# Scores and group products in column tiles of 32: eight products of 64x32 in place of two of 64x128

**Trace summary.** The page is one execution under the profiler, slowest core; times in us unless marked ns, Lnnn a source line. Parts: engine busy times, 40 slices in busy tenths (PEclk is TensorE's granted clock), DMA queues, the critical chain, the costliest instruction groups (busy, mean ns, idle before and its releaser), DMA issues.

```text
span 1334.7 us, 20415 instructions
## 1 busy us (share of the span) xinstructions
PE 1192.9 (89%) x7888; PEld 375.6 (28%) x7888; DVE 674.3 (51%) x1209; ACT 1124.5 (84%) x1345; POOL 133.7 (10%) x152
## 2 busy tenths in 40 slices
PE   0876799999999999999999999999999999868794
PEld 0442122222222222222222222222222223346563
DVE  5675444455444544443344444343333443598987
ACT  2463799999999999999999999999999998647572
POOL 3233000001000100000000000000000011130113
PEclk9997799999999999999999999999999999989897
DMA  5123111111111111101100000000011000000003
GB/s 183 40 72 85 32 32 32 32 32 34 32 32 32 34 32 31 32 26 27 33 29 29 28 25 24 25 25 25 24 30 32 29 8 1 1 1 1 1 17 110
DMA packets 32668, 45.03 MB, mean 34 GB/s; under 512 B 5121, under 2 KB 24697, under 8 KB 32571
## 3 DMA queue, kind: packets, MB, share of 16 engines
q1 hardware_dynamic: 32571, 43.73, 11.1%
HBM read 31.00 MB, written 12.58 MB: 33 GB/s over the span
## 4 chain that ended last, share of the span: by engine, by line
PE 41%; ACT 24%; issue 19%; DVE 13%; POOL 1%; DMA 1%; SPq 0%; ACTq 0%; DVEq 0%; POOLq 0%
ACT work L584 22%; PE ps L1392 17%; PE ps L1379 11%; PE ps L1220 4%; PE ps L1227 3%; DVE stats L704 3%; PE ps L1295 2%; PE ps L1273 2%; DVE work L1113 1%; PE ps L1400 1%; DVE v_sb L1074 1%; DVE y_sb L1074 1%; DVE v_sb L961 1%; POOL k_three L349 1%; DVE group_max L881 1%
## 5 line engine op out<-in xcount | busy, mean ns | idle before, releaser
L584 ACT ACTIVATE work<-ps 128x1024 f32<-128x1024 f32 x1024 | 972.1, 1023 | 55.8 <-PE ps L1379 52.1
L1392 PE MATMUL ps<-work,v_head 128*32 128x512 f32 x4096 | 548.0, 607 | 0.5 <-ACT work L584 0.5
L1379 PE MATMUL ps<-q_three,k_three 64*128 64x512 f16 x2048 | 397.1, 387 | 38.8 <-ACT work L584 23.8
L881 DVE TENSOR_REDUCE group_max<-ps 128x2 f32<-128x1024 f32 x256 | 312.9, 1225 | 203.3 <-PE ps L1273 203.3
L1379 PEld LDWEIGHTS ps<-q_three,k_three 64*128 64x128 f16 x2048 | 98.1, 93 | 611.8 <-ACT work L584 506.5
L1392 PEld LDWEIGHTS ps<-work,v_head 128*32 128x32 f32 x4096 | 80.7, 108 | 130.7 <-issue 119.6
L970 DVE COPY oT<-ps 128x512 f32<-128x512 f32 x32 | 22.1, 691 | 184.1 <-PE ps L1392 184.1
L1273 PE MATMUL ps<-group_sums,q_three 48*128 48x512 f16 x512 | 99.7, 387 | 9.5 <-DMA q_three<-q_parts 6.0
L1213 PE MATMUL ps<-ident_sb,token 128*128 128x128 f32 x168 | 25.8, 304 | 58.8 <-DVE token L802 42.7
L377 POOL TENSOR_TENSOR v_head<-v_sb,one_col 128x256 f32<-128x256 f32 x32 | 19.6, 614 | 554.4 <-PE ps L1392 554.4
L888 DVE TENSOR_SCALAR shift_row<-ps 16x128 f16<-16x128 f32 x32 | 8.9, 279 | 81.2 <-PE ps L1280 81.2
(11 more groups left out here) (166 smaller groups left out, 864.0 us busy)
## 6 DMA issues: line engine op xcount, KB each, us to landing
k_three<-k_parts SPq DMA_DIRECT2D x62, 128.0 KB
q_three<-q_parts SPq DMA_DIRECT2D x62, 128.0 KB
x_sb<-in_x SPq DMA_DIRECT2D x8, 512.0 KB, 8.7
out<-y_sb SPq DMA_DIRECT2D x8, 512.0 KB, 2.9
k_three<-k_parts SPq DMA_DIRECT2D x62, 64.0 KB
q_parts<-parts SPq DMA_DIRECT2D x16, 240.0 KB, 5.8
k_parts<-parts SPq DMA_DIRECT2D x16, 240.0 KB, 5.7
k_three<-k_parts SPq DMA_DIRECT2D x62, 60.0 KB
```

Source lines behind the costliest of these rows:

```text
L584: nc.scalar.activation(probs[:, (g * KB + kb) % PROBS, :].rearrange("p (f a q) -> p f a q", f=2, a=2)[:, :, half, :], ps[:, half * 2:half ...
L881: nc.vector.tensor_reduce(group_max[:, g % 2, :, pair], ps[:, bank:bank + 2, :], AX_X, ALU.max).then_inc(s_gmax, 1)
L1379: last = nc.tensor.matmul(ps[:, half * 2 + n, :], kT[g % 3][rows, kb * P:(kb + 1) * P], qT[g % 3][rows, half * CT:(half + 1) * CT], start= ...
L1392: last = nc.tensor.matmul(ps[c * VW:(c + 1) * VW, 6 + g % 2, :], v_head[:, g % 2, kb, :], probs[:, (g * KB + kb) % PROBS, c * CT:(c + 1) * ...
```

**Old kernel.**

- time, median of 3 runs: 1336.19 us (1332.15 to 1336.5)
- the profiled execution's own time: 1336.52 us
- its span in the trace: 1334.7 us
- TensorE matmul busy: 1192.9 us, 89% of the span, 7888 instructions
- TensorE weight load busy: 375.6 us, 28%
- ScalarE busy: 1124.5 us, 84%
- VectorE busy: 674.3 us, 51%
- chain that ended last, by engine: PE 41%, ACT 24%, issue 19%, DVE 13%

**Task.**

```python
def attention(x, Wq, Wk, Wv, Wo):                 # x: (2, 2048, 256), 16 heads
    v = log_map(mu, x)
    q, k = proj_h(v @ Wq.T), proj_h(v @ Wk.T)     # (2, 16, 2048, 16): sqrt(1 + |space|^2 + EPS), space
    vv = heads(v @ Wv.T)
    sc = (-einsum('bhqi,bhki->bhqk', q[..., :1], k[..., :1])
          + einsum('bhqc,bhkc->bhqk', q[..., 1:], k[..., 1:])) / 16 ** 0.5
    out = einsum('bhqk,bhkc->bhqc', softmax(sc), vv)
    return project(exp_map(mu, out @ Wo.T))

x = x + layernorm(attention(layernorm(x), Wq, Wk, Wv, Wo))
x = x + layernorm(ffn(layernorm(x), W_r, W_k, W_v, mu_r, mu_k))
```

**Change tried.** Each of the two matmuls of `scores` and of `pair_scores` is split along its columns of weights into four of 32 columns, which write 32 partitions of PSUM each. `VW` is 32 and `P` is 128. The moving data of the four parts are the same, and the sums, the banks and the semaphores stay as they are.

```diff
@@ pair_scores
-                for half in range(2):
-                    row = half * HALF
-                    last = nc.tensor.matmul(ps[:, bank + half, :],
-                                            qT[g % 3][row:row + GROUP_ROWS, pair * P:(pair + 1) * P],
-                                            group_sums[row:row + GROUP_ROWS, g % 2, :], start=True, stop=True)
+                for part in range(P // VW):
+                    for half in range(2):
+                        row, first = half * HALF, pair * P + part * VW
+                        last = nc.tensor.matmul(ps[part * VW:(part + 1) * VW, bank + half, :],
+                                                qT[g % 3][row:row + GROUP_ROWS, first:first + VW],
+                                                group_sums[row:row + GROUP_ROWS, g % 2, :], start=True, stop=True)
                 last.then_inc(s_gps, 1)
@@ scores
-                for n in range(2):
-                    rows = slice(n * HALF, (n + 1) * HALF)
-                    last = nc.tensor.matmul(ps[:, half * 2 + n, :], kT[g % 3][rows, kb * P:(kb + 1) * P],
-                                            qT[g % 3][rows, half * CT:(half + 1) * CT], start=True, stop=True)
+                for part in range(P // VW):
+                    for n in range(2):
+                        rows, first = slice(n * HALF, (n + 1) * HALF), kb * P + part * VW
+                        last = nc.tensor.matmul(ps[part * VW:(part + 1) * VW, half * 2 + n, :],
+                                                kT[g % 3][rows, first:first + VW],
+                                                qT[g % 3][rows, half * CT:(half + 1) * CT], start=True, stop=True)
                 last.then_inc(s_scores, 1)
```

**Predicted.** It took ScalarE's exponential as the pace in attention, but TensorE where the second batch's projections are mixed in. Saving 15 us there and giving back 1 us made 1336 - 14 = 1322 us, range 1288 to 1372.

**Effect.** The kernel now needs 1.4% more time.

The changed kernel takes 1352.78 us (median of 4 runs, 1352.58 to 1352.88) against 1336.32 us of the kernel before in the same comparison: 1.0137 times as long, with a 95% interval of 1.0113 to 1.0161. It is slower by 16.5 us. Executions over 1.5% longer than the fastest of the same kernel are left out of every time on this page; they are three of the six of the kernel before with its weighting cut.

What follows compares the result with a forecast made beforehand.

Steps and rivals of the forecast that it cites:

- If equal column widths let the loads start early, 0.10 us is saved in each period: Scores to weighting, TensorE-bound stretch: early loads save 0.10 us per 1.95 us period, some 154 periods in 300 us, 15 us.
- a change of shape costs about 0.1 us: Scores to weighting: changing the tile's shape took 0.32 us, against about 0.22 us from scores to group product; this might be removed.
- Nothing is to be had there: Attention heads, 700 to 1000 us: ScalarE, active 296.19 of 300 us, sets the pace, so no gain is possible.
- the 1 us set aside for longer starts: Whole kernel: the longer starts of the added products give back 1 us of the saving.
- I expect the eight to run at the same time: Each scores or group pair: eight matmuls run together, so a pair still holds TensorE for about 0.22 us.
- The way named for the other side: Pairs, later heads too: tiles start one after another, 0.25 us lost in each of 157 periods, about 1375 us; slower 0.38.

**Why the prediction was wrong.**

**The main cause.** The change took 16.5 us because every scores pair finishes later, on a path that was already closed into a loop: exponential, scores of the next block, weighting, scores of the block after, and the exponentials of these. With eight products of 64x32 in place of two of 64x128, the exponential starts 481 ns after the first product of its scores instead of 431 ns, and the weighting 339 ns after the scores instead of 319 ns. A turn of the loop, two blocks of keys, takes 3807 instead of 3743 ns; 256 turns make 16.4 us. Of the 50 ns, 20 are the later start of the last product (23 ns after the first instead of 3); 30 lie between the last product's start and the exponential.

The Trainium skill, "TensorE: Matmul & The Clock Gate", Part 3, gives a pack of tiles about 4 ns for each tile after the first. An estimate by it is 24 ns for six more tiles; the traces have 20 ns here.

The Trainium skill, "TensorE: Matmul & The Clock Gate", Part 3, puts the semaphore tail of a pack at 25 ns, plus 4.7 ns a tile, plus 26.3 ns an increment. An estimate by it is 28 ns more with eight products than with two, and 9 more with four. The traces have 30 ns with eight, near the estimate, and 24 ns with four products of 64x64, which is not. The 30 ns are measured; what makes them is open.

**"If equal column widths let the loads start early, 0.10 us is saved in each period."** This step gave the forecast its sign, and it failed: the saving of 15 us that was added up from it did not come. That a change of shape costs about 0.1 us was right: with only the scores split, the steps between scores and group products grew from 0.22 to 0.34 and 0.32 us, and the kernel took 1374.38 us; with only the group products split it took 1363.46 us. That equal columns would be enough was shown by no row that the prediction used, and was wrong. The weighting uses 128 rows and the scores 64, and its loads idled 0.23 us before and after. The size mattered little: the period, put at 1.95 us, is 1.83 us in the timeline that it was read from (weighting at 702.56 and at 704.39 us), which would make the saving 16 us. Only when the weighting too was cut to 64x32 (half of its sum left out) did its loads start during the scores, and the kernel took 1312.25 us; with that cut but scores of 64x128, the gaps stayed at 319 and 995 ns, against 319 and 998. (The cut leaves half of the array's rows free behind the weighting, so that a kernel with the whole sum need not reach 1312.25 us.)

The Trainium skill, "TensorEngine Tiling (Array Packing)", Key Properties, says that changing the tiling mode drains TensorE, and that going from tile to tile does not. The traces agree: 64x128 to 128x32, 64x32 to 128x32, 64x128 to 64x32 all show 0.23 us of idle loads, and 64x32 to 64x32 none.

**"Nothing is to be had there", where ScalarE is active 296 of 300 us.** The reasoning took active time for pace. An exponential takes 1023 ns, but fed in time the next one starts 904 to 921 ns after it. In the kernel before they came every 960 ns from 500 to 1080 us; with scores, group products and weighting all cut to 64x32, 326 ScalarE instructions fitted into the 300 us that held 316 before. One exponential in four waited for TensorE: by the median it started 988 ns after the one before it. The wait was hidden, since the one before it was still running for 29 ns. So a delay of the scores on this loop moved the end, in the later heads too, and the 1 us set aside for longer starts became 16.4 us. This term, priced without a row, is the one that the loss comes from.

**"I expect the eight to run at the same time."** Right for TensorE's throughput: scores to group products took 0.22 us with eight products as with two. It is the end of the pair that is later, and this shows only where something waits for that end: a dependent engine, or a change of shape.

**The way named for the other side**, a pair that holds TensorE 0.1 us longer, for 1375 us, had the right direction and counted the later heads too, but not the mechanism: scores to group products stayed at 0.22 us, so a pair holds TensorE no longer. Its 0.1 us is five times the 20 ns that the weighting is late and twice the 50 ns that the exponential is. The range given, 1288 to 1372 us, holds the measured 1352.78 us, but no term of the sum leads there.

**What to carry to other kernels.**

In these runs the gap between two kinds of matmuls closed only when rows and columns of their tiles agreed; splitting a product to match one of the two bought nothing and made its end later. Splitting only one of two neighbours that had the same shape was worse: it opened a gap where there was none.

An engine that is active 98% of the time need not set the pace. Compare the distance between starts with the shortest distance that the trace shows, and add up the loop from start to start with the shortest time of each leg; if that sum meets the period, each ns put on any of its legs is paid once a turn (here 64 ns in each of 256 turns).

**What the runs showed of the hardware beyond that.**

In the kernel before, TensorE's granted clock was 0.50 (1.2 of 2.4 GHz) from 121 to 149 us, where TensorE was busy 11.66 of 27.3 us, and 1.00 from there to 200 us. With the weighting cut to 64 of 128 rows, the same number of instructions and columns, the clock fell at about the same time and stayed at 0.50 for longer: from 121 to 193 us where a scores pair is eight products of 64x32, and from 116 to 372 us, in a traced execution of 1434.04 us, where it is two of 64x128, though TensorE was busy 238 of these 256 us. In that execution the first four heads took 55.8 to 59.9 us each instead of 32.8 to 34.5, 97 us in all, though the run leaves out work. The later heads took 30.46 us instead of 30.49. The time of this kernel, 1385.25 us, is some 50 us above that of the kernel before; no execution of this length was traced, but the mean granted clock on record is 0.927 for them and 0.970 to 0.975 for the kernel before. What kept the clock low with fewer rows is not shown.
